# A graph network of five attention layers: destination rows kept in SBUF, all nodes carried through the layers in one dense stage

### What does this kernel compute?

```python
def _L2_gnn_ref(x, edge_index, Wq, bq, Wk, bk, Wv, bv, Ws, bs, ln_g, ln_b):
    N, E, D, H, HD, L = (50000, 12500, 128, 4, 32, 5)
    def _conv(x, src, dst, Wq, bq, Wk, bk, Wv, bv, Ws, bs):
        q = (x @ Wq + bq).reshape(n, H, HD)
        k = (x @ Wk + bk).reshape(n, H, HD)
        v = (x @ Wv + bv).reshape(n, H, HD)
        alpha = jnp.sum(q[dst] * k[src], axis=-1) / jnp.sqrt(jnp.float32(HD))
        amax = jax.ops.segment_max(alpha, dst, num_segments=n)
        ex = jnp.exp(alpha - amax[dst])
        denom = jax.ops.segment_sum(ex, dst, num_segments=n)
        attn = ex / (denom[dst] + 1e-16)
        out = jax.ops.segment_sum(v[src] * attn[:, :, None], dst, num_segments=n).reshape(n, H * HD)
        return out + x @ Ws + bs
    ...
    for i in range(1, 4):                       # layer 0 is the same, layer 4 has no norm and no residual
        res = h
        h = _conv(h, src, dst, Wq[i], bq[i], Wk[i], bk[i], Wv[i], bv[i], Ws[i], bs[i])
        h = gelu(_layernorm(h, ln_g[i], ln_b[i])) + res
    ...

edge_index = jnp.stack([src, dst])
x = _layernorm(x + _L0_gnn_ref(x, edge_index, ...))
x = _layernorm(x + _L1_gnn_ref(x, src, dst))
x = _layernorm(x + _L2_gnn_ref(x, edge_index, ...))
x = _layernorm(x + _L3_gnn_ref(x, src, dst, edge_weight, ...))
```

### What does the change do?

- `dense_chain` replaces update g and the five updates i0 to i4. It takes 100 chunks of 500 nodes, and for each chunk makes six rounds (the norm of the second block, four layers, and the last layer with its residual and norm), ten chunks in turn, rows held turned in SBUF. After every round it turns the rows back and stores them to a table of that layer. It counts on no edge arriving, so its rows are right for nodes that are no destination.
- `fill_rows` gathers the destination rows of all 25088 edge places once into `xd`, which stays in SBUF (turned, 128 x 25088) through all layers.
- `attend_rows` replaces `attend`. Queries and the product with `Ws` are made from `xd`; only source rows are gathered (four indirect DMAs a chunk). The softmax works on superchunks of 28 tiles, with the scores in 112 x 128 form; the sum over a segment inside a tile is a matmul with a 128 x 128 matrix of zeros and ones (`seg`), and a small scan carries across tiles. The norm, GELU and residual of the destination rows follow in the same loop, and the new rows are written, one row for each edge place, by plain DMAs behind the dense table of the next layer. Sources that are destinations themselves are read from there (`redirect`). Chunks pass 22 steps of a software pipeline, so that a layer has 71 steps for 49 chunks. The last layer scatters.
- `mark_tiles` makes the flags of the tiles and the matrices `seg` (128 x 25088) once. Sum f writes a tag beside each row; sum c clears one more table.

```diff
@@ build @@
-        update_nodes(nc, g, "g", TWICE, h[0], g.agg_d, h[1])
-        for n in range(LAYERS):
-            attend(nc, g, f"h{n}", h[at], wq[n], bq[n], wk[n], bk[n], wv[n], bv[n], g.agg_d)
-            ...
-                update_nodes(nc, g, f"i{n}", CONV, h[at], g.agg_d, h[to], bias=bs[n], ws=ws[n], gain=ln_g[n],
-                             offset=ln_b[n])
...
+                mark_tiles(nc, g, win)
...
+        sum_segments(nc, g, "f", h0, SAME_D, SRC_D, OUT_D, g.agg_d, tagged=True)
+        dense_chain(nc, g, h0, g.agg_d, ws, bs, ln_g, ln_b)
+        with nc.sbuf_tensor("xd", [P, EP], F32) as g.xd:
+            fill_rows(nc, g, g.table[0])
+            for n in range(LAYERS):
+                final = n == LAYERS - 1
+                attend_rows(nc, g, n, g.table[n], g.index(SRC_D) if n == 0 else g.redirect, wq[n], bq[n], wk[n],
+                            bk[n], wv[n], bv[n], ws[n], bs[n], None if final else ln_g[n], None if final else ln_b[n],
+                            None if final else g.table[n + 1][N:N + EP, :], g.table[n + 1] if final else None)
@@ dense_chain, TensorE: one step @@
+            def turn(n):                                    # first round only
+                for j in range(4):
+                    to = t_ps[:, j * NP:j * NP + NP]
+                    nc.tensor.matmul(to, x1_in[:, c % 3, j, :], two[0:NP, 0:NP], start=True, stop=False, ...)
+                    t = nc.tensor.matmul(to, agg_in[:, c % 3, j, 0:D], g.ident[0:NP, 0:NP], start=False, stop=True, ...)
+            def project(n):
+                    t = nc.tensor.matmul(to, wc[:, r - 1, :], x_of(n), start=True, stop=True)        # 128 x 500
+            def measure(n):
+                for j in range(4):
+                    t = nc.tensor.matmul(st_ps[0:NP, i:i + 1], sq[:, n % 2, j * NP:j * NP + NP],
+                                         g.mean_col[:, 0:1], start=True, stop=True)
+            def spread(n):
+                for j in range(4):
+                    t = nc.tensor.matmul(rb_ps[:, j * NP:j * NP + NP], rstd[:, b % 2, i:i + 1].to_broadcast([NP, P]),
+                                         g.ident[0:NP, 0:NP], start=True, stop=True)
+            def put(n):
+                for j in range(4):
+                    t = nc.tensor.transpose(o_ps[0:NP, n % 2, j, :], x[:, j * NP:j * NP + NP], g.ident[:, :])
+            for n in range(NSEQ + LQ + 2):                  # NSEQ = 600
+                if n < NSEQ:
+                    project(n)
+                if 0 <= n - 1 < NSEQ:
+                    measure(n - 1)
...
+                if 0 <= n - LQ < NSEQ:
+                    spread(n - LQ)
+                if 0 <= n - LQ - 2 < NSEQ:
+                    put(n - LQ - 2)
@@ attend_rows, TensorE: one step (waits left out) @@
+            for n in range(STEPS):                          # STEPS = 49 + 22
+                # scores, chunk n - 2
+                    for u in range(U):
+                        t = nc.tensor.matmul(sc_ps[:, i:J:ST], query[:, u * P:u * P + P], g.heads[:, 0:D:HD], ...)
+                # query and key, chunk n - 1
+                    nc.tensor.matmul(q_ps[:, :], w_sb[:, 1, :], g.xd[:, c * C:c * C + C], ...)
+                    nc.tensor.matmul(k_ps[:, :], w_sb[:, 0, :], xs[:, c % XR, :], ...)
+                # mean of squares, chunk n - 14
+                    for u in range(U):
+                        t = nc.tensor.matmul(st_ps[:, r * U + u:r * U + u + 1], sq[:, u * P:u * P + P], g.mean_col[:, 0:1], ...)
+                # segment sums, chunk n - 12
+                    for u in range(U):
+                        t = nc.tensor.matmul(g_ps[:, u * P:u * P + P], message[:, u, :], seg[:, c % 2, u * P:u * P + P], ...)
+                # rows times Ws plus the sums, chunk n - 13
+                    nc.tensor.matmul(y_ps[:, :], w_sb[:, 3, :], g.xd[:, c * C:c * C + C], start=True, stop=False)
+                    nc.tensor.matmul(y_ps[:, :], g.ident[:, :] if last else g.center[:, :], agg[:, :], start=False, stop=True)
+                # values, chunk n - 11
+                    for u in range(U):
+                        t = nc.tensor.matmul(v_ps[:, u, :], xs[:, c % XR, u * P:u * P + P], w_sb[:, 2, :], ...)
+                # source rows turned, chunk n
+                    for u in range(U):
+                        t = nc.tensor.transpose(t_ps[:, u * P:u * P + P], rows[:, n % 2, u, 0:D], g.ident[:, :])
+                # 1 / deviation spread, chunk n - 19
+                    for u in range(U):
+                        t = nc.tensor.matmul(rb_ps[:, u * P:u * P + P], rstd[:, b % 2, i:i + 1].to_broadcast([P, P]), g.ident[:, :], ...)
+                # new rows turned back, chunk n - 21
+                    for u in range(U):
+                        t = nc.tensor.transpose(t_ps[:, u * P:u * P + P], x[:, u * P:u * P + P], g.ident[:, :])
@@ attend_rows, GpSimd @@
+                    after(pool, turned, n - 1)
+                    if layer == 0:
+                        after(pool, redirected, n - 1)
+                    for u in range(U):
+                        nc.gpsimd.indirect_dma_start(out=rows[:, n % 2, u, :], out_offset=None, in_=table, ...)
@@ mark_tiles, VectorE, and its stores @@
+            for n in range(NB):                             # 14 blocks of 14 tiles
+                for t in range(BLOCK):
+                    ins = nc.vector.tensor_scalar(seg[:, n % 2, t * P:t * P + P], keys[:, n % 2, t * P:t * P + P],
+                                                  keycol[:, n * BLOCK + t:n * BLOCK + t + 1], None, ALU.is_equal)
```

More of the change, by code:

```diff
@@ L52, with index, value @@
 assert EP % F == 0 and T % U == 0 and NC % 2 == 1 and NG % 2 == 0 and NP * RP == N
-SRC_D, DST_D, OUT_D, OUT_HE, WEIGHT, HE_S, OUT_S, CNT_D, CNT_S = range(9)
+SRC_D, DST_D, OUT_D, OUT_HE, HE_S, OUT_S, WEIGHT, CNT_D, CNT_S = range(9)
 NCOL = 9
+EARLY = (OUT_HE, HE_S, OUT_S, CNT_D, CNT_S)
 SAME_D, SAME_S, PENALTY = range(3)
 class Program:
-    pass
+    def index(self, k):
+        return self.indices[k][:, :]
+    def value(self, k):
+        return self.values[k][:, :]
 def chunks(eng, body):
@@ L122, in constants @@
     g.heads = sb("heads", [P, P], F32)
-    g.col = sb("col", [P, NCOL, T], F32)
-    g.idx = sb("idx", [P, NCOL, T], I32)
+    g.indices = {k: sb(f"index{k}", [P, T], I32) for k in (SRC_D, DST_D, OUT_D)}
+    g.values = {WEIGHT: sb("weights_d", [P, T], F32)}
+    g.center = sb("center", [P, P], F32)
+    g.mean_col = sb("mean_col", [P, 1], F32)
+    g.head_rows = sb("head_rows", [J, P], F32)
+    g.tile_sel = sb("tile_sel", [J, ST], F32)
+    g.go_all = sb("go_all", [P, T], F32)
+    g.rec = sb("rec", [P, 2], I32)
+    g.redirect = sb("redirect", [P, T], I32)
     with ExitStack() as ctx:
@@ L129, in constants @@
         ident_done = sem("ident_done")
+        heads_done = sem("heads_done")
+        half_sel = ctx.enter_context(nc.sbuf_tensor("half_sel", [J, 2, ST], F32))
         block = ctx.enter_context(nc.Block())
@@ L139, in _ @@
                 nc.vector.memset(g.heads[s, s], 1.0).then_inc(all_done, 1)
-            dve.wait_ge(all_done, HEADS)
+            nc.vector.memset(g.mean_col[:, :], 1.0 / D)
+            nc.vector.memset(g.head_rows[:, :], 1.0).then_inc(set_up, 1)
+            dve.wait_ge(ident_done, 1)
+            nc.vector.tensor_scalar(g.center[:, :], g.ident[:, :], -1.0 / D, None, ALU.add)
+            tiles = g.ident[0:J, 0:J].rearrange("j (h t) -> j h t", h=HEADS)
+            nc.vector.tensor_tensor(half_sel[:, :, :], tiles[:, 0:2, :], tiles[:, 2:4, :], ALU.add).then_inc(all_done, 1)
+            dve.wait_ge(all_done, HEADS + 1)
+            nc.vector.tensor_tensor(g.tile_sel[:, :], half_sel[:, 0, :], half_sel[:, 1, :], ALU.add
+                                    ).then_inc(all_done, 1)
+            dve.wait_ge(all_done, HEADS + 2)
         @block.gpsimd
@@ L146, in _ @@
                                     base=0, pattern=[[-1, P]], channel_multiplier=1).then_inc(ident_done, 1)
+            pool.wait_ge(set_up, 3)
+            by_head = g.head_rows[:, :].rearrange("j (h d) -> j h d", h=HEADS)
+            nc.gpsimd.affine_select(out=by_head, in_=by_head, compare_op=ALU.is_ge, fill=0.0, base=0,
+                                    pattern=[[-ST, HEADS], [0, HD]], channel_multiplier=1).then_inc(heads_done, 1)
+            pool.wait_ge(heads_done, 1)
+            nc.gpsimd.affine_select(out=by_head, in_=by_head, compare_op=ALU.is_ge, fill=0.0, base=ST - 1,
+                                    pattern=[[ST, HEADS], [0, HD]], channel_multiplier=-1).then_inc(heads_done, 1)
+            pool.wait_ge(heads_done, 2)
             pool.wait_ge(ident_done, 1)
@@ L385, in _, with describe @@
                 cur = (cur + 1 + 8) % 2
-def describe(nc, g, key, pay, wt):
+def describe(nc, g, key, pay, wt, win):
     with ExitStack() as ctx:
@@ L518, in _ @@
                 dve.wait_ge(turned_ready, n + 1)
-                link(nc.vector.tensor_copy(g.col[:, n, :].rearrange("p (q h) -> p h q", h=2),
```

(128 more changed lines are left out.)

1221 lines of the change are left out of this document (1045 added, 176 removed).

### What does the profiler show before the change?

The page is one execution under the profiler, slowest core; times in us unless marked ns, Lnnn a source line. Parts: engine busy times, 40 slices in busy tenths (PEclk is TensorE's granted clock), DMA queues, the critical chain, the costliest instruction groups (busy, mean ns, idle before and its releaser), DMA issues. The chain is left out here.

```text
span 10078.2 us, 88451 instructions
## 1 busy us (share of the span) xinstructions
PE 3946.2 (39%) x16909; PEld 2759.5 (27%) x16909; DVE 4953.1 (49%) x11537; ACT 2944.6 (29%) x7064; POOL 7392.6 (73%) x7425
## 2 busy tenths in 40 slices
PE   0221122210011255574555555565555745566220
PEld 0221112110010133352334433343333533344220
DVE  8211111114613655595556855587555965556229
ACT  1111111113402511273114621165112731146006
POOL 0577777777876777697777977788776977744779
PEclk9655555555555577797778877787777977788555
DMA  0333422226624622372225622274223722268239
GB/s 22 96 110 109 115 71 61 60 64 168 191 64 149 220 59 59 102 211 73 59 59 151 177 58 59 56 198 130 60 59 89 211 85 60 59 181 260 64 82 276
DMA packets 461499, 1118.45 MB, mean 111 GB/s; under 512 B 132886, under 2 KB 206680, under 8 KB 461352
## 3 DMA queue, kind: packets, MB, share of 16 engines
q1 hardware_dynamic: 292008, 769.77, 26.6%
q0 software_dynamic: 169344, 347.16, 12.7%
HBM read 713.83 MB, written 402.57 MB: 111 GB/s over the span
## 5 line engine op out<-in xcount | busy, mean ns | idle before, releaser
L866 POOL DMA_INDIRECT h2rows<-h,h2source_rows x392 | 391.2, 998 | 130.4 <-issue 111.2
L866 POOL DMA_INDIRECT h3rows<-h,h3source_rows x392 | 391.1, 998 | 130.4 <-issue 112.8
L866 POOL DMA_INDIRECT h4rows<-h,h4source_rows x392 | 388.0, 990 | 130.3 <-issue 111.8
L866 POOL DMA_INDIRECT h1rows<-h,h1source_rows x392 | 388.7, 991 | 129.2 <-issue 110.1
L866 POOL DMA_INDIRECT h0rows<-h,h0source_rows x392 | 388.2, 990 | 129.1 <-issue 109.2
L665 PE MATMUL fturned<-ident,frows 128*128 128x128 f32 x196 | 54.6, 433 | 695.7 <-DMA frows<-h,fsource_rows 695.7
L898 PE MATMUL h0t_src<-ident,h0rows 128*128 128x128 f32 x196 | 54.1, 430 | 625.1 <-DMA h0rows<-h,h0source_rows 625.1
L711 DVE TENSOR_TENSOR_SCAN ctotal<-csame,ctotal,cmessage 128x512 f32<-128x512 bf16 x48 | 61.6, 1284 | 449.2 <-ACT cmessage L735 449.2
L711 DVE TENSOR_TENSOR_SCAN atotal<-asame,atotal,aturned 128x512 f32<-128x512 bf16 x48 | 61.4, 1280 | 433.9 <-PE aturned L665 433.9
L637 POOL DMA_INDIRECT he<-cdone,ctarget_rows x196 | 222.0, 1133 | 62.2 <-issue 59.0
L711 DVE TENSOR_TENSOR_SCAN btotal<-bsame,btotal,bturned 128x512 f32<-128x512 bf16 x48 | 61.4, 1280 | 419.3 <-PE bturned L665 419.3
(11 more groups left out here) (515 smaller groups left out, 18775.9 us busy)
## 6 DMA issues: line engine op xcount, KB each, us to landing
agg_s<-azero SPq DMA_DIRECT2D x50, 500.0 KB
agg_d<-bzero SPq DMA_DIRECT2D x50, 500.0 KB
enode<-in_x SPq DMA_DIRECT2D x50, 448.0 KB
eagg_in<-agg_s SPq DMA_DIRECT2D x50, 448.0 KB
h<-eresult SPq DMA_DIRECT2D x50, 448.0 KB
gnode<-h SPq DMA_DIRECT2D x50, 448.0 KB
gagg_in<-agg_d SPq DMA_DIRECT2D x50, 448.0 KB
h<-gresult SPq DMA_DIRECT2D x50, 448.0 KB
```

What stands on the lines that cost most here:

```text
L866: nc.gpsimd.indirect_dma_start(out=rows[:, par, k, u, :], out_offset=None, in_=table, in_offset=bass.IndirectOffsetOnAxis(ap=source_rows[: ...
```

### How long did it take before?

| | |
|---|---|
| median of 3 runs | 10079.12 us |
| profiled execution | 10079.92 us |
| span of its core | 10078.2 us |
| busy, share of the span | GpSimd 73%, VectorE 49%, TensorE 39%, ScalarE 29% |
| mean granted TensorE clock | 0.68 |
| moved to and from HBM | 713.83 MB read, 402.57 MB written |

### Did it help?

Slower: a run takes 3.2% more time than it did.

The changed kernel takes 10391.4 us (median of 4 runs, 10388.75 to 10398.23), beside 10075.51 us for the kernel before on the same chip: a ratio of 1.0315, with a 95% interval of 1.0297 to 1.0333. It is slower by 316 us where 9840 us had been predicted.

What follows compares the result with a forecast made beforehand. The prediction took TensorE to set the pace of both new stages: 3200 us kept ahead, 190 marking, 2340 dense chain, 260 filling, 3050 attention and 800 kept behind sum to 9840 us, between 9150 and 10650.

Steps and rivals of the forecast that it cites:

- GpSimd's issue of twelve indirect DMAs a chunk bound the old edge stages: Old attention layers' edge stage: GpSimd issues 588 indirect DMAs in about 760 us, 1.29 us each, which sets its time.
- TensorE would set the pace: Both new stages, dense chain and attention: TensorE's work sets the step time; an attention step adds up to 9.0 us.
- The dense chain at 3.65 us of work and 0.25 of waits a step: Dense stage: 3.9 us a step with waits, times 600 steps, about 2340 us.
- A layer as 49 steps of 10 us and 120 us for filling, draining and the superchunks' round trips: Attention layer: 10 us a step with waits, plus 22 filling and draining steps and seven superchunks' round trips, about 610 us.
- the last layer costs what the others do: Attention stage: all five layers priced alike at about 610 us each, 3050 us together.
- The forecast gain of 240 us: Whole kernel: 9840 us forecast, faster than the kernel before; chance of faster 0.58, no difference 0.05, slower 0.37.
- The slow case named in the prediction, 10710 us: TensorE at 0.72 clock, waiting on VectorE: dense step 4.6 us, attention layer 700 us; chance of slower 0.37.
- Filling the rows and marking the tiles: Setup stages: 196 gathers at 1.29 us, 260 us with the end; marking with matrices written once, estimated at 190 us.

### Why was the prediction wrong: where the gain went?

The prediction said 9840 us, faster; the kernel took 10391.4 us, 3.15% slower. Of the 551 us between forecast and measurement 370 are the last attention layer, 160 the four others and 125 the dense chain; marking tiles and filling rows took 104 less than forecast. In short: the change frees GpSimd and hands the work to TensorE, which then sets the pace of both new stages and has little to give; and the last attention layer makes TensorE wait in each of its steps, which alone is 330 us. With those waits taken out (gathers issued ahead of scatters, and the centring product fed from rows that are there already) the kernel took 10075.4 us, the time of the kernel before.

- **That GpSimd's issue of twelve indirect DMAs a chunk bound the old edge stages: right.** With the four gathers of destination rows left out and the rest kept, the old kernel took 9183.9 us, 897 us less. The issue alone would have given 5 x 253 us, 10.3 us a chunk; it took 11.8, with GpSimd waiting 49 us a layer for rows made by VectorE. This is also where the expected gain can be seen: not fetching those rows was worth 897 us (they are needed, so this is a price and no kernel), and the rewrite that achieves it costs all of that and 316 us more.
- **That TensorE would set the pace: right.** A quiet attention step takes 8.81 us with TensorE busy throughout. The prediction added up 9.0 from the trace of the kernel before, but two groups of small products were priced at 0.95 us each, a duration, where the next group starts after 0.80; with that the sum is 8.7. In the dense stage TensorE was busy 2183 of 2408 us, and doubling the four one-column products of each step lengthened the kernel by 566 us, all of the added work.
- **The dense chain at 3.65 us of work and 0.25 of waits a step: the waits were too small.** It took 2465 us (2340 predicted). A step of the middle rounds took 3.04 us (3.2 predicted), but in the first rounds, where each step needs a newly loaded chunk, TensorE waited 171 us in 36 steps, in the trace for those loads, with a clock of 0.84 over ten such steps; the 36 steps took 11.9 us each where those between them took 4.83. No run took these waits away; without them the stage would be some 250 us shorter by these figures (36 x 7.1), an estimate. As it is, it takes longer than the five old updates and the sum's update, which fit in about 2290 us (415, 415, 420, 420, 390 and 230 us). Merging them into one stage gained nothing: it saves loads, and in the old updates VectorE was the busy engine, for 78 of 80 us.
- **A layer as 49 steps of 10 us and 120 us for filling, draining and the superchunks' round trips: too small.** A middle layer took 650 us, not 610. Each superchunk is a chain of TensorE and VectorE taking turns; leaving out the softmax of six of seven took 110 us off a layer, 18 us apiece. What was not added in is what a wait does to the clock. Three such steps take 49.9 us where quiet ones take 26.4. Of these 8.6 are idle, but the granted clock is 0.73, so much of the work runs at 1.2 GHz rather than 2.4: after a wait of 2.25 us a product of 1.10 us took 2.05. Making two useless products at each such wait brought the same three steps to a clock of 1.00 and 37.5 us, and the kernel down by 217 us, to 10174.2 us, though it does more. The Trainium skill, in "TensorE: Matmul & The Clock Gate", section "HAM oscillation — how this bites in real kernels", tells of a matmul kernel that waits for a load in every turn of its loop and starts each next turn at the half rate. The trace agrees, with waits on VectorE in place of loads: 0.73 around a superchunk, 1.00 in quiet steps.
- **That the last layer costs what the others do (five layers at 610 us each): wrong, and the step that failed most.** It took 980 us, not 610. Two things cost in it that no other layer has. GpSimd issues the next gathers behind scatters that wait for the end of the step; TensorE waited 128 us for rows. And the centring product stands in the same step as the product, the GELU and the sum it depends on; TensorE waited 104 us for that. With steps of about 20 us in place of 8.8 the clock stayed at 0.76. Putting the gathers ahead gave 106 us; feeding the centring product from rows that are already there as well (which changes the result) gave 316 in all, and left a layer of 669 us; the layer's added product, scatters and table loads thus cost at most 20 us. These waits account for the 316 us by which the kernel is slower. The forecast gain of 240 us is another matter: it went because waits were put too low in the other layers and in the dense chain.
- **The slow case named in the prediction, 10710 us, had the right mechanism in the wrong place.** It put TensorE at the old stage's clock everywhere. The dense stage held 0.95; the loss sat in the attention layers, 0.84 and 0.76.
- **Filling the rows and marking the tiles: right, and too high.** Filling took 255 us (260 predicted). Marking was put at 190 us, for which no row stood; sum a starts 105 us later than before, and update e 91 us.

Not tried: how the changed kernel would stand with both mends and the useless products together, and a version whose last layer keeps its result and still spreads the sum over two steps. Nor was the dense stage tried with its loads issued earlier.

### What carries over to other kernels?

Before moving work off the engine that binds, add up the engine that receives it, step by step, and price what is to be saved (here: the gathers left out, 897 us) on its own. In a software pipeline one item that is produced and consumed in the same step undoes the depth of all the others: read every variant of the loop body, the last layer's too, for a round trip between engines or an in-order queue that puts the next load behind the last store. A wait of 2 us on TensorE can cost its length and then a stretch at half rate: in three steps here 8.6 us of idle time came with 12.4 us lost to the clock.

### What did the runs show of the hardware?

- Two 512-column float32 products thrown away at each wait, 112 instructions a layer, made a layer 51 us shorter, as the granted clock rose from 0.84 to 0.93. Waits of 1.7 to 2.3 us, four in 50 us, came with a mean clock of 0.73; behind the first of them, 1.91 us after steps without a gap, a 512-column product took 2.06 us instead of 1.10. After another wait of 1.82 us the products kept their time.
- A float32 product of one column is not cheap: four of them took 0.81 us by their starts, nearly as much as four of 128 columns (0.89 us). Each is two instructions in the trace, and the weights are the 128-column side. The Trainium skill, "TensorE: Matmul & The Clock Gate", section "LDWEIGHTS (loading the stationary operand)", puts the time of a load down to its columns. The trace agrees: with equal weights an instruction took 0.10 us for one moving column and 0.11 for 128.
